# GpSimd subtracts the low pieces of the last gate and up chunk; VectorE splits wd2 and wd3 together behind the first chunk

## The edit

The four low pieces `gu30` to `gu33` move from VectorE to GpSimd's loop, where they wait for the gate scale (`scale_ready`) and for their high pieces. VectorE's split of `wd3`, which stood behind chunk 1, now stands behind chunk 0, right after that of `wd2`.

```diff
-            for name in GU_EARLY:
+            for n, name in enumerate(GU_EARLY + GU_LATE[KD:]):
+                if n == len(GU_EARLY):
+
+                    pool.wait_ge(scale_ready, 1)
                 raw, hi, lo = weight(name)
                 pool.wait_ge(w_hi[name], 1)
                 for o in range(0, raw.shape[1], PIECE):
...
             dve.tensor_scalar(gate_scale[:, :], rstd[:, LN2:LN2 + 1], 1.0 / IN_SCALE, None, ALU.mult).then_inc(scale_ready, 1)
-            for name in GU_LATE[KD:]:
-                low(name)
...
-                if c < 2:
-                    split_wd(f"wd{2 + c}")
+                if c == 0:
+                    split_wd("wd2")
+                    split_wd("wd3")
```

## What the kernel has to compute

```python
x = x + _layernorm(_L0_attn_ref(_layernorm(x), Wq, Wk, Wv, Wo))
x = x + _layernorm(_L0_ffn_ref(_layernorm(x), w_gate, w_up, w_down))
# _L0_ffn_ref:
xf = x / 128.0
gate, up = einsum('bsh,ih->bsi', xf, w_gate), einsum('bsh,ih->bsi', xf, w_up)
inter_q = trunc(clip(silu(gate) * up * 128.0, -128.0, 127.0)).astype(int8)
down = einsum('bsi,hi->bsh', inter_q, w_down)
out = trunc(clip(down * 128.0, -128.0, 127.0)).astype(int8)
```

## Where the time went without the edit

| | |
|---|---|
| time, median of 3 runs | 94.67 us (94.64 to 94.86) |
| profiled execution: its own time, and the span of its slowest core | 94.91 us, 92.9 us |
| spans of the 8 cores | 91.1 to 92.9 us |
| busy share of the span | PE 84%, VectorE 76%, ScalarE 53%, GpSimd 30% |
| busy from 64 to 76 us of the span | PE 12.00, VectorE 11.60, ScalarE 4.05, GpSimd 0.00 us |

### One profiled run, no edit

How to read it: one execution, slowest core, us unless ns; L and a number is a source line. 1 busy time by engine, 2 the same in 40 slices (tenths; PEclk the granted TensorE clock), 3 DMA queues, 4 the chain that set the end, 5 groups by cost and what they waited for, 6 DMA issues and landing times.

```text
span 92.9 us, 1483 instructions; the slowest of 8 cores (91.1 to 92.9 us)
## 1 busy us (share of the span) xinstructions
PE 78.1 (84%) x530; PEld 59.5 (64%) x531; DVE 70.6 (76%) x167; ACT 49.6 (53%) x92; POOL 28.1 (30%) x45
## 2 busy tenths in 40 slices
PE   4994999999996999999979879969999999985000
PEld 1351998898794576733654376629999999974000
DVE  4616989978669999880999965889999998435930
ACT  5013545439999699967798275935512321443100
POOL 7950089300499999442900000000000000000000
PEclk9999999999999999999999999999999999999655
DMA  0989999999899999971000000000000000000030
GB/s 6 249 170 308 341 340 302 339 349 318 319 369 340 324 362 343 372 279 49 0 0 0 0 0 7 0 0 0 0 0 0 0 7 0 0 0 0 0 116 0
DMA packets 2599, 13.02 MB, mean 140 GB/s; under 512 B 288, under 2 KB 800, under 8 KB 1696
## 3 DMA queue, kind: packets, MB, share of 16 engines
q1 hardware_dynamic: 2448, 12.80, 42.4%
q10 hardware_dynamic: 144, 0.13, 0.4%
HBM read 12.66 MB, written 0.26 MB: 139 GB/s over the span
## 4 chain that ended last, share of the span: by engine, by line
PE 60%; ACT 18%; DVE 7%; DMA 6%; issue 2%; SPq 1%; DVEq 0%; ACTq 0%
PE ps L972 16%; PE ps L739 10%; DMA x<-x 6%; PE ps L988 6%; PE ps L861 6%; PE ps L878 6%; ACT guh L386 4%; PE ps L734 3%; ACT guh_late L386 3%; PE ps L831 3%; ACT qT L400 2%; PE ps L766 2%; ACT probs L450 2%; PE ps L900 2%; PE ps L867 2%
## 5 line engine op out<-in xcount | busy, mean ns | idle before, releaser
L355 POOL TENSOR_TENSOR gul<-gu_raw,guh 128x256 fp32r<-128x256 f32 x24 | 17.4, 768 | 11.6 <-ACT guh L386 11.6
L596 DVE TENSOR_REDUCE mx<-ps 128x1 f32<-128x512 f32 (+3 forms) x24 | 13.3, 593 | 2.3 <-PE ps L839 2.0
L450 ACT ACTIVATE probs<-ps 128x384 f32<-128x384 f32 (+1 forms) x24 | 11.7, 531 | 2.7 <-PE ps L867 2.6
L861 PE MATMUL ps<-qT,kT 128*128 128x256 f32 (+2 forms) x32 | 10.9, 393 | 0.1
L782 PE MATMUL ps<-warm 128*128 128x512 bf16 x31 | 8.9, 439 | 1.4 <-POOL warm L322 1.3
L831 PE MATMUL ps<-kT,qT 128*128 128x512 f32 (+2 forms) x24 | 9.0, 396 | 0.3 <-ACT qT L400 0.2
L861 PEld LDWEIGHTS ps<-qT,kT 128*128 128x128 f32 x32 | 5.4, 190 | 3.5 <-ACT probs L450 2.3
L972 PE MATMUL ps<-gul,x2h 128*128 128x384 f32 (+2 forms) x32 | 7.6, 319 | 0.0
L613 DVE TENSOR_TENSOR wdl<-wd_raw,wdh 128x1536 fp32r<-128x1536 f32 (+1 forms) x4 | 6.9, 1728 | 0.1
L782 PEld LDWEIGHTS ps<-warm 128*128 128x128 bf16 x32 | 3.4, 110 | 5.5 <-issue 2.1
L386 ACT ACTIVATE guh<-gu_raw 128x768 fp32r<-128x768 f32 x8 | 6.6, 842 | 0.0
(11 more groups left out here) (108 smaller groups left out, 180.8 us busy)
## 6 DMA issues: line engine op xcount, KB each, us to landing
gu_raw<-gu SPq DMA_DIRECT2D x2, 1536.0 KB, 16.4
wd_raw<-wd SPq DMA_DIRECT2D x1, 2816.0 KB, 16.7
gu_raw<-gu SPq DMA_DIRECT2D x1, 1408.0 KB, 24.6
x<-x SPq DMA_DIRECT2D x4, 256.0 KB, 6.1
wq<-wq SPq DMA_DIRECT2D x1, 1024.0 KB, 9.5
wo_raw<-wo SPq DMA_DIRECT2D x1, 1024.0 KB, 21.0
gu_raw<-gu SPq DMA_DIRECT2D x1, 1024.0 KB, 27.5
wk<-wk SPq DMA_DIRECT2D x1, 256.0 KB, 6.2
```

The costliest lines, as they stand in the source:

```text
L355: ins = pool.tensor_tensor(lo[:, cols], raw[:, cols], hi[:, cols], ALU.subtract)
L450: act.activation(probs[half][:, 2 * pair + e, o:end], ps[:, S_BANK[n % len(S_BANK)], 0:end - o], ACT.Exp, scale=float(SCALE)).then_inc(exp ...
L596: dve.tensor_reduce(mx[j][:, qb, heads[0]:heads[-1] + 1], bank(max_bank(u))[:, 0:(qb + 1) * P * len(heads)].rearrange("p (e n) -> p e n", ...
L861: pe.matmul(dst, kT[:, j, e, kb * P:(kb + 1) * P], src, start=(kb < TB - 1), stop=False, skip_group_check=True)
```

## On the chip

Change in run time: +2.9%.

| | before | with the change |
|---|---|---|
| time, median | 94.66 us (94.57 to 94.86, 4 runs) | 97.50 us (97.29 to 97.94, 4 runs) |
| profiled execution: its own time, span of its slowest core | 94.91 us, 92.9 us | 97.94 us, 95.9 us |
| spans of the 8 cores | 91.1 to 92.9 us | 93.2 to 95.9 us |

The ratio is 1.029, with a 95% interval of 1.026 to 1.033. The change makes the kernel 2.84 us slower, more than twice the loss that was forecast.

The account below looks back on a forecast made before the run. The prediction took TensorE to bound the kernel where the change acts. It summed 94.67 + 1.05 (stall for the second chunk) + 0.1 (GpSimd beside VectorE) to about 95.8 us, between 95.3 and 96.7 us, with chance 0.91 for slower.

Parts of the forecast that it names:

- TensorE bounds the FFN, and the low pieces gain nothing by leaving VectorE: Gate, up and down products: TensorE works without a gap; first chunk's product can start no earlier, so moving pieces gains nothing.
- GpSimd is done ahead of the last chunk's gate products: Eight GpSimd operations, about 6.1 us, would end by 73.5 us, ahead of the last chunk's gate products at 77.19 us.
- The place of wd3 costs about 1.05 us beyond a slack of 0.8 us: Second chunk: wd3's split ahead of it delays its integers 1.86 us; slack 0.8 us, so TensorE stalls about 1.05 us.
- I add 0.1 us for GpSimd and VectorE working at the same time in the first chunk: First chunk: a guessed 0.1 us added to the sum for both engines working at once.
- The stall could lower TensorE's clock … for up to another microsecond: Work behind the second chunk's stall: a slow-side case of up to another microsecond, not in the sum.
- The tail, from the last output transfer on: Kernel's end, from the last output transfer: the prediction claimed no change there and gave it no term.

## Afterwards

### Why the prediction was wrong

The main cause of the slowdown is that VectorE brings the second chunk's integers 3.6 us later, and TensorE, which bounds the FFN, waits for them. Of the 3.6 us, 1.87 us is the split of wd3, which now stands ahead of the second chunk, and 1.73 us comes from GpSimd's pieces running beside VectorE's integer operations, which the prediction had at 0.1 us. The slack took up 0.8 us of it: before the change the integers were ready that long before TensorE came for them.

The sum that the runs bear out, on the slowest cores: TensorE reaches the second chunk's transposes 2.83 us later, then loses 1.50 us at half clock, and the last output transfer is some 1.6 us shorter (1.9 us instead of 3.5). That is 2.73 us, and 2.84 us was measured (94.66 to 97.50 us). The spans of the two profiled executions differ by 3.0 us; 0.25 us of that lies ahead of the first chunk's product, whose start varies from 67.22 to 67.65 us over the slowest cores of the traces of this case. The prediction had 1.15 us.

**TensorE bounds the FFN, and the low pieces gain nothing by leaving VectorE: right.** The first chunk's product starts with TensorE's up product, as before; VectorE's time ahead of it only became idle, 2.70 us instead of 0.29 us.

**GpSimd is done ahead of the last chunk's gate products: right.** It ended at 70.67 us and was needed at 80.6 us. TensorE did not wait for it.

**The place of wd3 costs about 1.05 us beyond a slack of 0.8 us: right.** With the low pieces back on VectorE and only wd3 moved, TensorE came 1.11 us late and the kernel took 96.17 us, 1.1% more than before.

**"I add 0.1 us for GpSimd and VectorE working at the same time in the first chunk", called a guess: this is the step that failed.** The term measured 1.73 us in the first chunk. An integer operation of 192 columns took 0.25 us before and 0.79 us beside GpSimd's operations, which start every 0.70 us whether VectorE works or not: each integer operation ended some 0.1 us behind the end of a GpSimd operation, one for one. With GpSimd's operations half as long the integer operations took 0.52 us, so they wait for a whole GpSimd operation. The product that reads PSUM took 0.74 us in both cases; it does not meet GpSimd. The slack takes up less than half of this term even by itself: with wd3 back behind the second chunk, and GpSimd keeping the pieces, TensorE still came 0.97 us late. The two delays add to 3.6 us on one path, and the slack is spent once.

The kernel before had shown the effect already, during attention, where GpSimd's last pieces run beside VectorE's splits of wd0 and wd1 (timeline, slowest core before the change):

```profile
43.52 2.82 POOL L355 TENSOR_TENSOR gul<-gu_raw,guh 128x256 fp32r<-128x256 f32 x3 [2.98 <-ACT guh L386]
...
44.21 1.54 DVE L617 CAST wdh<-wd_raw 128x1536 fp32r<-128x1536 f32 x1 [2.37 <-DMA wd_raw<-wd]
...
45.79 2.17 DVE L613 TENSOR_TENSOR wdl<-wd_raw,wdh 128x1536 fp32r<-128x1536 f32 x1
...
47.88 0.95 DVE L617 CAST wdh<-wd_raw 128x1536 fp32r<-128x1536 f32 x1
...
48.86 1.76 DVE L613 TENSOR_TENSOR wdl<-wd_raw,wdh 128x1536 fp32r<-128x1536 f32 x1
```

Beside GpSimd the cast took 1.54 us and the subtraction 2.17 us; the same two operations took 0.95 and 1.76 us once GpSimd had ended. So the trace at hand already showed that VectorE's operations lose time beside GpSimd's, 0.59 us on the cast alone, and the term need not have been a guess of 0.1 us. GpSimd lost time there too: the last of its three operations took 1.45 us instead of 0.73 us.

The Trainium skill's page "SBUF — State Buffer", section "Who interferes with whom", states that some VectorE operations, `tensor_scalar` and casts in their two-port mode and operations with two SBUF inputs, need a port pair that GpSimd also uses, and that whoever issues first has it for the whole instruction while "the other fully blocks". The traces agree: 0.25 us became 0.79 us, the operations with two SBUF inputs went from 0.61 to 1.15 us for two once GpSimd's work reached them, and GpSimd's operation behind VectorE's cast took 1.45 us. That these operations of VectorE ran in the two-port mode is not recorded in a trace.

**"The stall could lower TensorE's clock … for up to another microsecond": it did, but it was kept out of the sum and mis-sized.** After 2.50 us of idle time five of eight cores fell to half clock, and the last chunk's gate and up took 4.01 us instead of 2.88 us; with the down products ahead of them the loss is 1.50 us. With ten products that nobody reads run in that wait all eight cores kept the full clock and the kernel took 96.32 us instead of 97.50 us. After idle times of 0.64 and 0.95 us, in the two kernels with one half of the change each, no core's clock fell.

**The tail, from the last output transfer on, has no term in the sum: wrong, in the other direction.** It gave back some 1.6 us, which was luck, as nothing in the change aimed at it; without that the forecast would have missed by more. Before the change a load of instructions falls into the last output transfer. The packet records show that on each of the eight cores the transfer's last packet ends within 0.06 us after this load (on the slowest core the load starts 0.47 us behind the transfer's first packet and takes 1.19 us, and the transfer's last packet ends at 1.71 us). With the change, and four operations fewer in VectorE's program, the load comes over 3 us after the transfer's first packet, behind its end and the end of the span (97.65 us on the slowest core, whose span is 95.9 us). Four small operations, memsets of one column, put back into VectorE's program with the whole change brought the load and the long transfer back and the time to 98.90 us; eight such operations on GpSimd in the kernel before did not take them away. That the load is VectorE's own was not seen by name; what is shown is that these four operations decide where it falls.

The Trainium skill's page "Runtime: NRT & Kernel Launch", section "Instruction fetch mechanics", states that each sequencer fetches its next block of instructions through a DMA queue while it runs, and that this is mostly hidden. One such load was not hidden here: where it fell into the kernel's last transfer, that took 3.5 us on the slowest core before the change, against 1.9 us where the load came behind it.

### What to carry to other kernels

Before work is moved to an idle engine, look at what the engine beside it does in that time: here VectorE's integer operations, whose inputs all lie in SBUF, stood still for each GpSimd operation and took up to three times their own time (0.79 us instead of 0.25 us). Look also whether the trace at hand shows the two engines together elsewhere, and take the price from there. Find the slack at the consumer once, and set the sum of all delays against it, since the two halves of this change, which each cost TensorE about 1 us, cost it 2.8 us together. When a stall is predicted for TensorE, price the clock behind it as a case of its own, and compare the tail of the kernel too: a gain there can hide part of a loss elsewhere. With the pieces on GpSimd and wd3 left in its old place the kernel took 0.7% less time than before, though TensorE came 0.97 us later.

### What was not expected of the hardware

- GpSimd's eight moved operations lost nothing in the contention: they started every 0.70 us or so (5.65 us in all), alone and beside VectorE, while VectorE's operations of 0.25 us took 0.79 us. Beside VectorE's longer operations it was not so: during attention, in the kernel with the change, one GpSimd operation took 2.24 us instead of 0.73 us, beside a subtraction of VectorE that took 2.17 us instead of 1.76 us.
- Shorter GpSimd operations helped each VectorE operation (0.52 us) and not the chunk: sixteen operations took 7.09 us instead of 5.65 us and so met more of VectorE's work. TensorE's wait grew from 2.50 to 2.75 us.
- The same idle time of 2.50 us dropped the clock on five cores and left it on three in one execution; the five lost 1.3 to 1.5 us. What decides between them is not shown.
- Four small operations more or less in VectorE's program moved the kernel's end by 1.2 to 1.4 us, through the place at which a load of instructions falls.
